# Local attention stream: the norm and the sines one unit later, both halves of the output projection in one unit

## The diff under test

The norm of q and k (`qk_norm`) moves from unit 5 to unit 6 of VectorE's program, the sines from unit 6 to unit 7. On TensorE the first half of the output projection moves from slot 6B to slot 7A, behind `h_turn` and ahead of `own_scores`; the second half stays in 7B. `y_finish`, in unit 7 of three steps of layer 0, now comes behind the sines.

```diff
@@ side (t_tensor) @@
-        elif slot in ("6B", "7B") and is_tile(a - 1):
-            out_project(a - 1, int(slot == "7B"))
-        elif slot == "7A" and is_tile(a - 3):
-            h_turn(a - 3)
+        elif slot == "7A":
+            if is_tile(a - 3):
+                h_turn(a - 3)
+            if is_tile(a - 1):
+                out_project(a - 1, 0)
+        elif slot == "7B" and is_tile(a - 1):
+            out_project(a - 1, 1)
@@ t_vector @@
-            elif h == 5 and is_tile(a + 2):
+            elif h == 6 and is_tile(a + 2):
                 qk_norm(a + 2)
-            elif h == 6 and is_tile(a + 2):
-                sines(a + 2)
-            elif h == 7 and l == 0 and -2 <= a <= 0:
-
-                if a == -2:
-                    y_stats(14)
-                    y_stats(15)
-                y_finish((12, 14, 15)[a + 2])
+            elif h == 7:
+                if is_tile(a + 2):
+                    sines(a + 2)
+                if l == 0 and -2 <= a <= 0:
+
+                    if a == -2:
+                        y_stats(14)
+                        y_stats(15)
+                    y_finish((12, 14, 15)[a + 2])
```

## The computation

```python
xn = _layernorm(x)
s = attention_relu(xn)                # 16 heads, layer norm at its end
g = silu(ffn(xn))                     # two layers, below
return x + s * g

def _layer(x, wqkv, qs, ksc, wo, lg, lb, w1, b1, w2, b2):   # x: 2048 x 1024 a core
    q, k, v = split(shift_token(x) @ wqkv)    # 8 heads of 64
    q = l2norm(q) * qs
    k = l2norm(k) * ksc
    q, k = rotary_xpos(q, k)                  # t * cos * scale + rotate_half(t) * sin * scale
    o = local_attention(q, k, v)              # a row sees itself and the 512 before it
    x = x + o @ wo
    h = layernorm(shift_token(x)) * lg + lb
    a, g = split(h @ w1 + b1)
    return x + (a * gelu(g)) @ w2 + b2
```

## The kernel as it stood

| | |
|---|---|
| fastest of 3 runs | 2347.77 us |
| profiled execution, its own time | 2351.68 us |
| its span (slowest of 8 cores; all: 2332.9 to 2350.1) | 2350.1 us |
| TensorE (PE) busy | 2120.3 us, 90% |
| VectorE (DVE) busy | 1189.8 us, 51% |
| ScalarE (ACT) busy | 948.2 us, 40% |
| GpSimd (POOL) busy | 764.5 us, 33% |
| 880 to 940 us, inside layer 0's stream stage: PE, DVE, ACT, POOL busy | 47.20, 47.68, 36.35, 29.24 us of 60 |
| the same stretch: granted TensorE clock, share of full speed | 0.88 |
| VectorE idle before the norm (L1169), until the reciprocal norms (ACT ss, L1275) | 38.1 us, 32 times |

### Its profile

The page is one execution under the profiler, slowest core; times in us unless marked ns, Lnnn a source line. Parts: engine busy times, 40 slices in busy tenths (PEclk is TensorE's granted clock), DMA queues, the critical chain, the costliest instruction groups (busy, mean ns, idle before and its releaser), DMA issues.

```text
span 2350.1 us, 38426 instructions; the slowest of 8 cores (2332.9 to 2350.1 us)
## 1 busy us (share of the span) xinstructions
PE 2120.3 (90%) x12720; PEld 1025.8 (44%) x12720; DVE 1189.8 (51%) x1690; ACT 948.2 (40%) x1625; POOL 764.5 (33%) x601
## 2 busy tenths in 40 slices
PE   4999999999977787879999999878788799999998
PEld 2444333333334555554444444334555544444443
DVE  3414887777766777762211121147777731111136
ACT  2413877777734556543110110045555431101121
POOL 1000135555546554433400301034445335003011
PEclk9999999999998888879999999988888799999999
DMA  9603401111063000024930445100000239504558
GB/s 221 174 1 80 91 10 37 38 44 38 28 169 113 15 11 15 12 50 85 158 57 3 79 74 123 32 4 13 14 12 14 50 64 152 87 1 65 79 152 300
DMA packets 53403, 162.32 MB, mean 69 GB/s; under 512 B 6016, under 2 KB 6784, under 8 KB 52704
## 3 DMA queue, kind: packets, MB, share of 16 engines
q0 software_dynamic: 30560, 90.19, 21.7%
q1 hardware_dynamic: 20352, 61.29, 8.1%
q10 hardware_dynamic: 2304, 8.39, 0.9%
HBM read 199.70 MB, written 25.17 MB: 96 GB/s over the span
## 4 chain that ended last, share of the span: by engine, by line
PE 81%; DVE 8%; issue 6%; ACT 2%; DMA 1%; DVEq 0%; ACTq 0%; POOLq 0%
PE psum L1624 25%; PE psum L1644 13%; PE psum L569 10%; PE psum L912 6%; PE psum L559 6%; PE psum L464 5%; PE psum L971 4%; PE psum L361 2%; PE psum L575 2%; PE psum L1056 2%; PE psum L1014 2%; DVE nm L1127 2%; DMA w<-wv_a 1%; DVE ss L1161 1%; DVE atT L1120 1%
## 5 line engine op out<-in xcount | busy, mean ns | idle before, releaser
L1624 PE MATMUL psum<-h2T,w1b 128*128 128x512 bf16 x2752 | 596.6, 379 | 3.7 <-DVE z L1763 3.1
L1624 PEld LDWEIGHTS psum<-h2T,w1b 128*128 128x128 bf16 x2752 | 268.5, 98 | 327.0 <-issue 5.6
L1696 ACT ACTIVATE gel<-psum,b1g 128x512 f32<-128x512 f32 (+1 forms) x176 | 111.4, 684 | 608.7 <-PE psum L1624 608.7
L626 DVE TENSOR_SCALAR wst<-psum 128x1024 bf16<-128x1024 f32 x256 | 312.0, 1222 | 63.5 <-PE psum L559 63.5
L696 ACT ACTIVATE wst<-psum 128x1024 bf16<-128x1024 f32 x256 | 261.7, 1023 | 106.2 <-PE psum L559 103.0
L1246 ACT ACTIVATE attn<-psum,nm 128x640 bf16<-128x640 f32 (+4 forms) x256 | 186.2, 727 | 248.1 <-DVE nm L1127 244.8
L1750 DVE SCALAR_TENSOR_TENSOR h4a<-psum,b1a,gel 128x512 bf16<-128x512 f32 x136 | 96.1, 747 | 362.1 <-ACT gel L1696 361.8
L569 PE MATMUL psum<-wst,va 128*128 128x512 bf16 x1024 | 270.7, 381 | 4.5 <-DVE wst L626 2.3
L1644 PE MATMUL psum<-w2b,h4a 128*128 128x512 bf16 x1088 | 240.3, 379 | 0.0
L1014 PE MATMUL psum<-kz,qr 128*128 128x128 bf16 (+1 forms) x752 | 163.1, 265 | 77.6 <-DVE atT L1120 77.3
L1500 POOL DMA_DIRECT2D w1b<-w_f x88 | 48.5, 552 | 535.4 <-PE psum L1624 530.7
(11 more groups left out here) (119 smaller groups left out, 2744.0 us busy)
## 6 DMA issues: line engine op xcount, KB each, us to landing
w1b<-w_f POOLq DMA_DIRECT2D x84, 512.0 KB, 6.0
w2b<-w_f POOLq DMA_DIRECT2D x22, 512.0 KB, 9.2
xr<-x SPq DMA_DIRECT2D x16, 512.0 KB, 7.3
scr_xn<-xr ACTq DMA_DIRECT2D x16, 512.0 KB, 5.8
yx<-scr_xn SPq DMA_DIRECT2D x16, 512.0 KB, 3.6
scr_s<-yx SPq DMA_DIRECT2D x16, 512.0 KB, 2.7
z<-scr_xn SPq DMA_DIRECT2D x16, 512.0 KB, 7.3
xf<-x POOLq DMA_DIRECT2D x16, 512.0 KB, 6.1
```

The source lines that it names most:

```text
L626: e.tensor_scalar(ws[:, i % 4, :], bank(k, 2 * (ring_item(i) % 3), 2), 0.0, None, ALU.max).then_inc(s["ev_dve"], 1)
L1624: ins = e.matmul(pair[:, nch * 512:(nch + 1) * 512], w[:, kk, ag * 128:(ag + 1) * 128], h2T[:, kk, half * 1024 + nch * 512:half * 1024 + ( ...
```

## Expected

No engine is full; the loop is bound by what VectorE and TensorE wait for in order. 28 steps x 1.4 us = 39 us, from 2351.7 to 2312 us, 1.7%; range 2272 to 2345 us.

## Measured

New time over old: 0.9827, so faster.

| | before | after |
|---|---|---|
| times of the comparison | 2347.77, 2349.86 us | 2305.93, 2306.35, 2308.20 us |
| ratio to before, 95% interval | | 0.9827 [0.981, 0.9845] |
| spans by core in the profile | 2332.9 to 2350.1 us | 2298.0 to 2304.8 us |
| PE, DVE, ACT, POOL busy | 2120.3, 1189.8, 948.2, 764.5 us | 2076.5, 1189.9, 947.5, 766.3 us |

The kernel is 1.7% faster, some 42 us. VectorE, ScalarE and GpSimd do the same work in the same time, so what went is waiting. (PE has 206 fewer recorded matmuls after; the program has not, so its busy time is not compared.)

What follows compares the result with a forecast made beforehand.

Steps and rivals of the forecast that it cites:

- The 1.22 us go: VectorE's wait for the reciprocal norms in unit 5: gone, as in unit 6 they are long ready; 1.22 us.
- Unit 5 becomes a bare unit and waits 0.52 and 0.39 us: Unit 5, with the norm moved out, still has VectorE waits of 0.52 and 0.39 us.
- In unit 6 TensorE no longer carries the first half of the projection, so the 1.23 us go too: VectorE's 1.23 us wait in unit 7 for transposes queued behind the projection's first half should go.
- 0.65 us of waiting are left in unit 7: Unit 7: last scores come 2.07 us after the eviction, the sines cover 1.42 us, so 0.65 us of wait stay.
- 1.4 us a step: Gain taken per step, with 1.84 us reckoned, or 1.09 us with the half at the slower rate.
- 28 steps: All jobs run together in 14 steps of each layer, so the gain counts 28 times: 39 us.
- Where less idle time keeps TensorE at its quicker rate, more comes: An extra gain from TensorE's rate beyond the reckoned waits; no size given.
- The strongest case for a slower kernel: Unit 7's turn of h and both halves at the slower rate delay scores, net 0.5 us a step: 2366 us; slower by over 2%: 0.05.
- within 2%: The chance, 0.57, that the time changes by no more than 2%; faster by over 2% had 0.38.

## Afterwards

### Why the prediction was right in its number and wrong in its parts

The main cause. A step is one tile of 128 rows, taken through eight units, one for each head. VectorE used to stand 1.22 us in unit 5 of each full step until ScalarE had the reciprocal norms; taken one unit later, the norm finds them ready (38.1 us of such waits before, 4.4 after). That pause was also part of TensorE's idle time in units 5 and 6, after which TensorE in most steps ran at its low clock level (1.2 of 2.4 GHz) into unit 7, through the output projection. After the change the low level is shorter and in full steps falls ahead of the projection (granted clock of the full steps, over all cores, 0.90 before and 0.94 after). So a full step took 22.16 us before and 20.38 after, on the mean of the eight cores. Both halves are shown by runs. With the reciprocals made one unit earlier and nothing else changed, the kernel before took 0.9882 of its time, with that clock at 0.91. With TensorE's gaps filled by unused transposes and the wait left in place, it took 0.9875, with the clock at 1.00. With both edits it took 0.9768; the change took 0.9827, and with the gaps filled 0.9756. With the rate held in both kernels the change is worth 1.2%. The other 0.5% of its 1.7% is, by difference, TensorE's rate; the intervals of these ratios reach up to 0.5% either way, so the split is rough.

Point by point:

- "The 1.22 us go": right. No norm of a full step waits for the reciprocals any more.
- "Unit 5 becomes a bare unit and waits 0.52 and 0.39 us", that is, a unit without a side job: right, 0.53 and 0.40 us in a full step.
- "In unit 6 TensorE no longer carries the first half of the projection, so the 1.23 us go too" (VectorE's wait in unit 7 for transposes, before the eviction): this step failed. The wait went, but the half's place was not what had caused it. With the gaps filled and the half still in unit 6, that eviction did not wait at all, and in the 36 steps of the kernel before, of 176 on its eight cores, in which the half ran at the quick rate (some 1.02 us), it waited 0.13 us at most. The 1.23 us were the price of the low rate, at which the half took 1.87 us. With VectorE's moves made and the half left in unit 6, the half took 1.02 us and VectorE did wait 0.89 us there, but for another reason: TensorE stood 0.86 us for the later norm. The step was then 20.79 us, against 20.38 with the half moved and 22.16 before. Moving the halves alone made the kernel slower, 1.0182 of before: TensorE idled 1.52 us in unit 6, ran nearly all of unit 7 at the low rate, and VectorE waited 2.79 us.
- "0.65 us of waiting are left in unit 7", before the maximum: too high. In a full step of layer 0 none is recorded there: the turn of h took 0.61 us instead of 1.04.
- "1.4 us a step": too small, because the rate was taken as given and 1.4 was put between 1.84 and 1.09. On core 3, the slowest before, the last eleven steps of layer 0 took 248.9 us before and 223.1 after, those of layer 1 248.6 and 224.0: 2.29 us a step. The mean of all eight cores is 1.78.
- "28 steps": too many. The first four steps of layer 0, which have little or no attention in them, took the same core 68.9 us before and 69.6 after; in layer 1 63.5 and 63.2. Only 22 steps gain: 22 x 2.29 = 50 us on that core (its span fell from 2350.1 to 2298.8), where 28 x 1.4 = 39 us was said. The other cores had been quicker before, so the slowest span fell by 45.3 us and the times by some 42. Two wrong terms met, by luck: the 2312 us forecast lie 4 to 6 us above the 2306 to 2308 measured.
- "Where less idle time keeps TensorE at its quicker rate, more comes" was the mechanism of a large part, and had no price: with the rate held in both kernels 1.11 of the 1.78 us a step are left, so some 0.67 are its. Its price could have been read: on core 7 of the profile before, full steps of the same program took 21.1 us where the half ran at the quick rate, and up to 23.8 us where it took 1.87.
- The strongest case for a slower kernel, 2366 us, had both halves at the slower rate in unit 7. In the changed kernel they ran at the quick rate. What it feared came when the halves were moved alone: 2389 to 2390 us.
- The chances gave 0.57 to "within 2%", where the measured 1.7% lies; the gain is all the same clear of noise (interval 0.981 to 0.9845).

What is not settled: what decides where in a step the low rate begins. Before, it began in unit 5 of some steps and in unit 6 of others, and not in the same steps on all cores. The length of one pause does not decide it: behind an idle time of 1.52 us in unit 6 TensorE ran low when the halves were moved alone, and ran the half at the quick rate on core 7 before.

```profile
800.96 0.22 PE L1014 MATMUL psum<-kz,qr 128*128 128x128 bf16 x1 [1.52 <-DVE atT L1120]
801.02 0.22 PE L1018 MATMUL psum<-masks,ident 128*128 128x128 bf16 x1
801.26 1.02 PE L971 MATMUL psum<-wo,oT 128*128 128x512 bf16 x4
```

### What to carry to other kernels

When one engine's result is used in the same slot of a rotating schedule in which it is made, the using engine waits for the round trip each time. One slot of distance takes the wait away: here 1.22 us became nothing with the use one slot later, and 0.27 us with the making one slot earlier. Look then at what TensorE does during that wait: if its matmuls after a pause take nearly twice as long as the same ones elsewhere (1.87 against 1.02 us here), the pause costs twice, and the second price is paid by whatever stands behind it. To measure that second price, fill the gap with matmuls nobody uses, into a PSUM bank nobody reads then, read the granted clock and time it: here the clock went to 1.00 and the kernel before took 0.9875 of its time.

### What the runs showed of the hardware

- In the kernel before, TensorE fell to its lower clock level in a stretch (800 to 980 us, granted clock 0.87) where none of its recorded waits was longer than 1.9 us and it was recorded busy for 147.5 of 180 us. The Trainium skill, "TensorE: Matmul & The Clock Gate", section "A second HAM failure mode: psum-queue depth-cycling", tells of a kernel whose matmul groups leave short idle times often enough that the clock goes to and fro; the stretches at 0.87 here agree.
- 16 extra transposes of 128x128 a step, some 1.2 us of TensorE's time by their rows (0.83 and 0.39), kept the clock at 1.00 in the changed kernel's stretch and took 0.7% off its time.
- The low level cost cores of one execution differently: the eight spans of the kernel before lay 17 us apart, those of the changed kernel 7 us.
